# Second expert layer of a four-layer network: ring of eight sorted blocks, rows prepared in groups of eight tiles with the normalising on ScalarE

## The diff under test

The number of ring buffers for loaded and stored blocks, `RING`, goes from 4 to 8, and with it the distance at which loads are issued, from three blocks to seven. The preparation of a half is cut into three steps of two groups of eight tiles. VectorE computes the statistics of a group, with a shift of minus mean times reciprocal root, and ScalarE applies scale and shift. For the second half ScalarE does this at iterations 2, 7 and 12 of the block loop; that half's transposes and logits move to iterations 13 to 17, one row of four tiles each, and its counts from 24 to 25. The projection's bias is added in the state-space block before, in the operation that takes the forward projection out of PSUM, instead of in the expert layer. The names of the two new semaphores are left out.

```diff
--- before.py
+++ after.py
@@ -1126,7 +1126,8 @@
     dve.sem_inc(ready, 1)
 
 
-def mamba_direction(core, name, flipped, c_dram, part_dram, w, proj_dram, adds=False):
+def mamba_direction(core, name, flipped, c_dram, part_dram, w, proj_dram, bias_dram=None):
+    adds = bias_dram is None
 
     nc = core.nc
 
@@ -1162,6 +1163,8 @@
         xn, xT = sb("xn", [P, TPB, DIM]), sb("xT", [P, 2, KC, SEQ])
         u, sz = sb("u", [P, 2, CI, SEQ]), sb("sz", [P, 2, CI, SEQ])
         xd = sb("xd", [XD, SEQ])
+        if not adds:
+            bias = sb("bias", [P, DIM])
         parts = sb("parts", [P, 2, SEQ], BF16)
         e = sb("e", [P, CI, SEQ])
         rest = e[:, 0, :]
@@ -1185,7 +1188,7 @@
          out_ready, cat_ready, proj_ready, proj_read, stored, fetched, stats_ready, chain_dve, chain_act) = (sem(n) for n in names)
         c_loaded = [sem(f"c_loaded{i}") for i in range(RING)]
         block = sem.block()
-        LOADS, LATE_LOADS = 16 * 6, 16 * 4
+        LOADS, LATE_LOADS = 16 * 6, 16 * (4 if adds else 5)
 
         def time(ap):
 
@@ -1209,6 +1212,8 @@
             for dst, src in ((xproj_w, w["xproj_w"]), (out_w, w["out_w"]), (proj, proj_dram)):
                 sp.dma_start(dst[:, :, :], src.rearrange("(k p) n -> p k n", p=P)).then_inc(late_loaded, 16)
             sp.dma_start(dt_w[:, :], w["dt_w"]).then_inc(late_loaded, 16)
+            if not adds:
+                sp.dma_start(bias[:, :], row_of(bias_dram).broadcast_to([P, DIM])).then_inc(late_loaded, 16)
 
             def store_c(b):
 
@@ -1610,7 +1615,7 @@
                     own = y[:, 2 * half:2 * half + 2, :]
                     if not adds:
                         wait_from(dve, stored, 16 * b)
-                        dve.tensor_copy(own, pp).then_inc(proj_read, 1)
+                        dve.tensor_tensor(own, pp, bias[:, :].unsqueeze(1).broadcast_to([P, 2, DIM]), ALU.add).then_inc(proj_read, 1)
                     else:
                         dve.wait_ge(fetched, 16 * b + 16)
                         dve.tensor_tensor(own, pp, own, ALU.add).then_inc(proj_read, 1)
@@ -1677,18 +1682,18 @@
     row(BATCH - 1, 1, last=True, more=False)
 
 
-def mamba_layer(core, fw, bw, proj_w):
+def mamba_layer(core, fw, bw, proj_w, proj_b):
 
     nc = core.nc
     SCAN_N = fw["Alog"].shape[1]
     c_rows = nc.dram_tensor("c_rows", (2, 2, SCAN_N, SEQ), F32, kind="Internal").ap()
     part = nc.dram_tensor("part", (P, NT, DIM), F32, kind="Internal").ap()
-    mamba_direction(core, "fw", False, c_rows[0], part, fw, proj_w[0:DIM, :])
-    mamba_direction(core, "bw", True, c_rows[1], part, bw, proj_w[DIM:2 * DIM, :], adds=True)
+    mamba_direction(core, "fw", False, c_rows[0], part, fw, proj_w[0:DIM, :], proj_b)
+    mamba_direction(core, "bw", True, c_rows[1], part, bw, proj_w[DIM:2 * DIM, :])
     return part
 
 
-def expert_mlp_layer(core, router_dram, w1_dram, w2_dram, part_dram, post):
+def expert_mlp_layer(core, router_dram, w1_dram, w2_dram, part_dram, affine):
 
     nc = core.nc
     E, _, H = w1_dram.shape
@@ -1698,14 +1703,15 @@
     ROWS = BATCH // HALVES
     BLOCKS = PICKS * TILES + E - 1
     ALL = HALVES * BLOCKS
-    RING = 4
-    AT_TURN, AT_LOGITS, AT_COUNTS = 4, 6, 24
+    RING = 8
+    SUBS, STEPS = 2, 3
+    AT_NORMAL, AT_TURN, AT_COUNTS = (2, 7, 12), 13, 25
     name = "moe1"
     with ExitStack() as ctx:
         sb = lambda n, shape, dt=F32: ctx.enter_context(nc.sbuf_tensor(f"{name}_{n}", shape, dt))
         ps = lambda n, shape: ctx.enter_context(nc.psum_tensor(f"{name}_{n}", shape, F32))
         sem = Signals(nc, ctx, name)
-        joined, rows = sb("joined", [P, TILES, DIM]), sb("rows", [P, 3, DIM])
+        joined, rows = sb("joined", [P, TILES, DIM]), sb("rows", [P, 2, DIM])
         xn = sb("xn", [P, HALVES, TILES, DIM])
         xT = sb("xT", [P, KC, SEQ])
         wr = sb("wr", [P, KC, E])
...
@@ -1768,7 +1774,7 @@
                 sp.dma_start(sorted_y[h][n * P:(n + 1) * P, :], ys[:, m % RING, :]).then_inc(block_stored[m % RING], 16)
 
             fetch(0)
-            for i, v in enumerate(post):
+            for i, v in enumerate(affine):
                 sp.dma_start(rows[:, i, :], row_of(v).broadcast_to([P, DIM])).then_inc(rows_loaded, 16)
             sp.dma_start(wr[:, :, :], router_dram.rearrange("(k p) n -> p k n", p=P)).then_inc(loaded, 16)
             for k in range(KC):
@@ -1897,11 +1903,10 @@
                     turn_hidden(m - 1)
                 if m > 1:
                     down(m - 2)
-                g, step = divmod(m - AT_TURN, TPB)
-                if 0 <= g < ROWS and step == 0:
-                    turn_input(ROWS + g)
-                if 0 <= g < ROWS and step == AT_LOGITS - AT_TURN:
-                    logits(ROWS + g)
+                if AT_TURN < m <= AT_TURN + ROWS:
+                    logits(ROWS + m - AT_TURN - 1)
+                if AT_TURN <= m < AT_TURN + ROWS:
+                    turn_input(ROWS + m - AT_TURN)
                 if m == AT_COUNTS:
                     counts(1)
             turn_hidden(ALL - 1)
@@ -1938,8 +1943,26 @@
                 wait_from(act, block_stored[m % RING], 16 * (m // RING))
                 act.activation(ys[:, m % RING, :], py[:, m % 2, 0:DIM], ACT.Copy).then_inc(y_copied, 1)
 
-            for u in range(ROWS):
-                copy_input(u)
+            def normalise(h, step, sub):
+                order = STEPS * SUBS * h + SUBS * step + sub
+                act.wait_ge(stats_done, order + 1)
+                for i in range(TILES // SUBS):
+                    t = TILES // SUBS * sub + i
+                    at = TILES * h + t
+                    src = joined[:, t, :] if step < STEPS - 1 else core.X[:, at, :]
+                    to = joined[:, t, :] if step < STEPS - 1 else xn[:, h, t, :]
+                    last = act.activation(to, src, ACT.Identity, bias=core.row_rs[:, 1, at:at + 1], scale=core.row_rs[:, 0, at:at + 1])
+                    if step == STEPS - 1 and t % TPB == TPB - 1:
+                        last.then_inc(xn_ready, 1)
+                if step < STEPS - 1:
+                    last.then_inc(normal_done, 1)
+
+            for step in range(STEPS):
+                for sub in range(SUBS):
+                    normalise(0, step, sub)
+                    if step == STEPS - 1:
+                        for u in range(ROWS // SUBS * sub, ROWS // SUBS * (sub + 1)):
+                            copy_input(u)
             exp_gap(0)
             copy_block(0)
             for m in range(ALL):
@@ -1950,9 +1973,11 @@
                     copy_hidden(m - 1)
                 if m > 1:
                     take(m - 2)
-                g, step = divmod(m - AT_TURN, TPB)
-                if 0 <= g < ROWS and step == 0:
-                    copy_input(ROWS + g)
+                if m in AT_NORMAL:
+                    for sub in range(SUBS):
+                        normalise(1, AT_NORMAL.index(m), sub)
+                if AT_TURN <= m < AT_TURN + ROWS:
+                    copy_input(ROWS + m - AT_TURN)
                 if m == AT_COUNTS:
                     exp_gap(1)
             copy_hidden(ALL - 1)
@@ -1963,7 +1988,6 @@
         def _(dve):
             chain = Chain(dve, chain_dve)
             dve.wait_ge(consts, 3)
-            dve.wait_ge(rows_loaded, 16 * 3)
 
             def stats_of(tiles, own):
                 for t, tile in enumerate(tiles):
@@ -1975,31 +1999,28 @@
                 y, v, half, t = (core.row_rs[:, i, own] for i in range(4))
                 chain.mark(dve.tensor_scalar(v, core.row_mv[:, own, 1], LN_EPS, None, ALU.add))
                 rsqrt(dve, chain, y, v, half, t)
-
-            def normal(to, tile, t):
-                return dve.tensor_scalar(to, tile, core.row_mv[:, t, 0:1], core.row_rs[:, 0, t:t + 1], ALU.subtract, ALU.mult)
-
-            def prepare(h):
-                mine = slice(TILES * h, TILES * (h + 1))
-                wide = lambda i: rows[:, i, :].unsqueeze(1).broadcast_to([P, TILES, DIM])
-                xb = core.X[:, mine, :]
-                dve.wait_ge(fetched, 16 * (h + 1))
-                chain.link(dve.tensor_tensor(joined[:, :, :], joined[:, :, :], wide(0), ALU.add))
-                for again in range(2):
-                    stats_of([joined[:, t, :] for t in range(TILES)], mine)
-                    for t in range(TILES):
-                        chain.mark(normal(joined[:, t, :], joined[:, t, :], mine.start + t))
-                    chain.wait()
-                    if not again:
-                        chain.link(dve.tensor_tensor(joined[:, :, :], joined[:, :, :], wide(1), ALU.mult))
-                        chain.link(dve.tensor_tensor(joined[:, :, :], joined[:, :, :], wide(2), ALU.add))
-                chain.link(dve.tensor_tensor(xb, xb, joined[:, :, :], ALU.add))
-                dve.sem_inc(joined_free, 1)
-                stats_of([core.X[:, t, :] for t in range(mine.start, mine.stop)], mine)
-                for t in range(TILES):
```

(37 more changed lines are left out.)

## What the kernel has to compute

```python
# end of the layer 1 attention part
out = jnp.concatenate([out_fw, out_bw], axis=-1) @ proj_w.T + proj_b
mu = out.mean(-1, keepdims=True)
var = out.var(-1, keepdims=True)
return (out - mu) / jnp.sqrt(var + 1e-05) * ln_w + ln_b
...
# layer 1 feed-forward part: router_w (8, 256), w1 (8, 512, 256), w2 (8, 256, 512)
tokens = x.reshape(-1, hidden)
logits = tokens @ router_w.T
topv, topi = jax.lax.top_k(logits, K)                 # K = 2
w = jax.nn.softmax(topv, axis=-1).astype(tokens.dtype)
gate = jnp.zeros((T, n_experts), tokens.dtype).at[jnp.arange(T)[:, None], topi].add(w)
out = jnp.zeros_like(tokens)
for e in range(n_experts):
    h = jax.nn.gelu(tokens @ w1[e].T, approximate=False)
    y = h @ w2[e].T
    out = out + gate[:, e:e + 1] * y
...
x = x + _layernorm(_L1_attn_ref(_layernorm(x, axis=-1), ...), axis=-1)
x = x + _layernorm(_L1_ffn_ref(_layernorm(x, axis=-1), L1_ffn_router_w, L1_ffn_w1, L1_ffn_w2), axis=-1)
```

## The kernel as it stood

| what | before |
|---|---|
| median of 3 runs | 7050.34 us (7034.27 to 7051.7) |
| the profiled execution, its time | 7038.41 us |
| the profiled execution, its span | 7036.6 us |
| TensorE matmul busy (PE) | 4767.9 us, 68% |
| VectorE busy (DVE) | 4734.1 us, 67% |
| ScalarE busy (ACT) | 2778.3 us, 39% |
| GpSimd busy (POOL) | 2769.2 us, 39% |
| mean granted clock of TensorE | 0.843 of full speed |

### Profiler output for the unedited kernel

One profiled execution on the slowest core, in us unless ns is written; L12 is line 12 of the kernel. 1 busy time (PEld: TensorE's weight loads), 2 busy tenths in 40 slices (PEclk: granted clock), 3 DMA queues, 4 the chain that ended last, 5 costly groups with the idle time before them and its releaser, 6 DMA issues. The chain is left out here.

```text
span 7036.6 us, 67314 instructions
## 1 busy us (share of the span) xinstructions
PE 4767.9 (68%) x20004; PEld 2416.9 (34%) x20004; DVE 4734.1 (67%) x10620; ACT 2778.3 (39%) x5353; POOL 2769.2 (39%) x1955
## 2 busy tenths in 40 slices
PE   4300105989977989877988871666638888568884
PEld 2200003545533333322333331433314444334443
DVE  6799995544447999977999987002066766745556
ACT  3222221111116666636666630222214444167780
POOL 1398893000017888766878862011031111010000
PEclk7655557999989999998999995888868989789997
DMA  0100000000003444433444442011032221044430
GB/s 29 58 0 0 0 1 14 0 24 0 0 13 117 144 140 142 140 120 104 148 147 144 146 130 97 29 53 51 30 93 72 75 65 53 3 74 76 73 52 31
DMA packets 252879, 473.10 MB, mean 67 GB/s; under 512 B 33215, under 2 KB 166783, under 8 KB 252287
## 3 DMA queue, kind: packets, MB, share of 16 engines
q1 hardware_dynamic: 246398, 452.28, 22.4%
q0 software_dynamic: 6144, 16.79, 0.8%
HBM read 408.02 MB, written 60.95 MB: 67 GB/s over the span
## 5 line engine op out<-in xcount | busy, mean ns | idle before, releaser
L1562 POOL TENSOR_TENSOR bw_G<-bw_G,bw_Cs 128x1024 f32<-128x1024 f32 x256 | 611.3, 2392 | 193.6 <-DVE bw_G L1631 192.2
L1562 POOL TENSOR_TENSOR fw_G<-fw_G,fw_Cs 128x1024 f32<-128x1024 f32 x256 | 611.2, 2391 | 193.4 <-DVE fw_G L1631 192.0
L1631 DVE TENSOR_TENSOR_SCAN bw_G<-bw_dA,bw_B 128x1024 f32<-128x1024 f32 x256 | 584.8, 2284 | 32.2 <-ACT bw_dA L1414 6.6
L1631 DVE TENSOR_TENSOR_SCAN fw_G<-fw_dA,fw_B 128x1024 f32<-128x1024 f32 x256 | 584.8, 2284 | 31.0 <-ACT fw_dA L1414 5.0
L1266 PE MATMUL bw_py<-bw_G,ident 128*128 128x512 f32 x1024 | 492.6, 604 | 6.9 <-POOL bw_G L1562 5.6
L1266 PE MATMUL fw_py<-fw_G,ident 128*128 128x512 f32 x1024 | 491.6, 603 | 6.4 <-POOL fw_G L1562 5.1
L2953 DVE CUSTOM_DVE_ANT_0 causal_prob<-causal_far,causal_pscore 128x384 f32<-128x384 f32 (+3 forms) x512 | 243.7, 486 | 279.6 <-PE causal_pscore L2716 278.2
L478 PE MATMUL scan_pk<-ident,qkv 64*128 64x64 f32 x384 | 51.9, 317 | 542.9 <-ACT scan_kqv L506 509.9
L1414 ACT ACTIVATE fw_dA<-fw_delta,fw_A 128x511 f32<-128x511 f32 x512 | 334.9, 716 | 155.8 <-DVE fw_G L1631 155.3
L1414 ACT ACTIVATE bw_dA<-bw_delta,bw_A 128x511 f32<-128x511 f32 x512 | 334.9, 717 | 153.2 <-DVE bw_G L1631 152.5
L523 ACT ACTIVATE scan_seen<-scan_states 128x1024 f32<-128x1024 f32 x128 | 131.1, 1024 | 617.6 <-DVE scan_states L635 470.7
(11 more groups left out here) (483 smaller groups left out, 11756.7 us busy)
## 6 DMA issues: line engine op xcount, KB each, us to landing
fw_Cs<-c_rows SPq DMA_DIRECT2D x256, 512.0 KB, 3.7
bw_Cs<-c_rows SPq DMA_DIRECT2D x256, 512.0 KB, 3.7
lsh_stack<-lsh_query_parts SPq DMA_DIRECT2D x256, 128.0 KB, 3.1
causal_stack<-qk_parts SPq DMA_DIRECT2D x256, 128.0 KB, 7.0
lsh_others<-lsh_angles SPq DMA_DIRECT2D x64, 256.0 KB, 4.0
qk_parts<-causal_parts SPq DMA_DIRECT2D x24, 512.0 KB, 4.1
sorted_x<-scan_blank SPq DMA_DIRECT2D x2, 4992.0 KB, 24.0
moe_xs<-sorted_x SPq DMA_DIRECT2D x78, 128.0 KB, 2.2
```

The source lines that it names most:

```text
L1562: pool.tensor_tensor(G[:, s % REUSE, :, :], G[:, s % REUSE, :, :], Cs[:, s % RING, :, :], ALU.mult).then_inc(hc_ready, 1)
L1631: dve.tensor_tensor_scan(flat(G[:, s % REUSE, :, :]), flat(dA[:, s % RING, :, :]), flat(B[:, s % 2, :, :]), 0.0, ALU.mult, ALU.add).then_i ...
```

## Measured

Change in run time: -5.4%.

| what | before | after |
|---|---|---|
| median | 7042.31 us (7034.0 to 7051.7) | 6662.99 us (6656.93 to 6669.46) |
| ratio after / before | | 0.9461, 95% interval 0.9442 to 0.948 |
| span of the profiled execution | 7036.6 us | 6655.1 us |
| last sums of the layer before to first block's transposes | 187.8 us | 156.9 us |
| block loop, first to last block's transposes | 700.1 us | 353.7 us |

The kernel is 379 us faster, 76 us more than the 303 us forecast by the sum. The two stretches in the table hold 377 us of it: 31 us ahead of the loop, 346 us in it.

A forecast was written before the change was run, and what follows sets the result against it. With load waits hidden, the prediction took the block loop to be TensorE bound. It summed 7050 - 285 (load waits) - 18 - 8 (head) + 6 (ScalarE stalls) + 2 (bias) = 6747 us, range 6705 to 6790.

The forecast's parts named there:

- The cause of the wait: Second expert layer's block loop: loads issue right after an earlier block's store; transposes start 2.3 us later, after 3.1 us idle.
- The time that remains per block: Block loop without load waits: 708 - 285 = 423 us, 5.4 us a block, TensorE bound; clock decides between 5.0 and 5.8.
- The 285 us: TensorE's idle time for loads over the block loop, 284.7 us, taken off because eight blocks in flight hide each landing.
- The head: Ahead of the block loop: new preparation takes 18 us off, lost overlap of scatter issue with VectorE's preparation another 8 us.
- ScalarE's stretches in the loop: Block loop: three stretches of 16 normalisations, 6.4 us each, stall TensorE about 2 us each, giving back 6 us.
- The second half's scatter: In the block loop: ready in time, needing about 53 us from its counts while 13 blocks at 5.4 us give 70.
- The projection's bias: Moved to the layer before the expert layer, where it costs 2 us; the 4.4 us bias add in the head goes.

## Looking back

### Why the prediction was right in kind and wrong in size

The main cause of the measured 379 us is the deeper ring, by two effects. With the ring alone deepened to seven and nothing else changed, the kernel took 6654.39 us against 6662.99 us with the whole change, and the block loop fell from 700.1 to 323.6 us. TensorE's waits for loads went, and with them the half clock that followed many of them. As an estimate, 77 periods that shrink from 7.94 to 4.10 us at full clock are 296 us, and the rest of the 376 us, some 80 us, is the clock; with the waits filled by matmuls of no use and the loads as late as before, 93 us of the loop went.

- **The cause of the wait: right.** The prediction read that a load is issued right after an earlier block's store, that TensorE waits about 3 us for it in every block, and that deeper buffers hide it. After the change one load wait of 4.4 us is left in the loop.

- **The time that remains per block: this step failed.** The prediction took 708 - 285 = 423 us for the loop, 5.4 us a block, with 5.0 us as the best that the clock allows. Measured were 4.10 us a block in steady state, 323.6 us for the loop with the ring alone deepened and 353.7 us with the whole change. The subtraction kept the busy time of before, whose matmuls had run at a granted clock of 0.85. With the four-buffer ring kept and the wait filled by matmuls of no use, the clock in the loop rose to 1.00 and the loop fell by 93 us, from 700.1 to 607.2 us; so the low clock was a cost of the waiting. The Trainium skill, "TensorE: Matmul & The Clock Gate", section "HAM oscillation — how this bites in real kernels", describes a matmul loop that falls to half clock after each DMA wait. The traces here agree for most of the blocks but not for all: of 74 periods in the loop before, each with a load wait, 54 took 9.5 us or more, and 20 took 7.2 to 8.1 us. The first product took 3.60 us in one of the slow blocks and 1.98 us in the faster block before it.

- **The 285 us: the right size for a partly wrong reason.** The prediction took 285 us of load waits out of the loop. 68.4 us of them is the wait ahead of the first block, for the first scatter; only 216 us lay in the loop. What made up for it was a hand-over that the best block of before still had. There the first product starts 0.85 us after the transposes; with loads in early it starts 0.22 us after. The trace puts this gap down partly to ScalarE's copy and partly to nothing it can name, and its cause stays open. At clock 1.00 a block went from 7.94 us (the kernel with the waits filled) to 4.10 us: 3.1 us between the second product and the next transposes, which start 2.95 us after its end in the one and 0.16 us before its end in the other, 0.63 us of this hand-over, and 0.1 us besides.

- **The head, the part of the layer ahead of its block loop: right, a little small.** Forecast were 18 + 8 = 26 us, measured 31: 17 us up to the first scatter's start (129.4 to 112.8 us after the last sums of the layer before), 14 us from there to the first block (58.4 to 44.1 us). The new preparation alone, with the ring at four, gave a ratio of 0.9956, 31 us.

- **ScalarE's stretches in the loop: too small by more than a factor of three.** For each of the three stretches in which ScalarE normalises 16 tiles of the second half, 6.4 us of work and 2 us of stall were forecast. A stretch takes 7.96 us, the wait it causes 3.7 to 4.6 us, and the clock falls after it: about 7.1 us each, 21 us in all, where the prediction had 6.

- **The second half's scatter: wrong, as a result of the first miss.** The prediction held that it needs about 53 us from the counts and that 13 blocks give it 70 us. It needed 54 us, from the counts at 4499.5 us to the first transposes at 4553.6 us, but at 4.10 us the blocks between, 12 rather than 13, gave only about 50. TensorE waited 4.4 us and then worked at half clock for one block, 7 us in all.

- **The projection's bias: 2 us forecast, nothing measured.** The operation that adds it takes 679 ns at the median, as the plain copy did.

The losses by ScalarE's stretches and by the second half's scatter cancel the head's gain: the loop is 30 us longer than with the deeper ring alone. With ScalarE's normalising spread over twelve iterations of the loop, four tiles in each, and the second half's counts four iterations earlier, the loop took 325.8 us and the kernel 6633.32 us, ratio 0.9434. So the changed preparation is worth 21 us by the medians (6654.39 - 6633.32) and 28 us by the traces' two stretches, head and loop; the layers ahead of them differ by 12 us between these two traces (last sums at 4188.4 and 4200.5 us). The change as it was made shows none of it.

### What to carry to other kernels

When a periodic wait is taken off TensorE, price what remains at the clock and hand-overs of uninterrupted work, not at the busy time that the trace shows beside the wait: here that was 4.1 us a block in place of 5.4. Check the longest single wait in a group before dividing the sum over a loop, since one of 68 us stood ahead of it. Work given to an engine with spare time must come in portions smaller than its slack per iteration (2.1 us here): 16 operations in a row cost about 7 us each time, four in each of twelve iterations cost nothing that the trace shows.

### What the runs showed of the hardware that was not expected

More work on TensorE made the kernel faster: 207 us of matmuls without a use, put where it had idled for 3 us a block, cut the loop by 93 us and the kernel to 0.9885 (0.9865 to 0.9906) of its time. In the changed kernel single waits of 3.7 to 4.6 us, after full-speed work, were each followed by a first product of 3.4 to 3.8 us instead of 1.88 us. ScalarE needs 0.50 us from one 128x256 normalisation in SBUF to the next (7.96 us for 16), more than VectorE's 0.33 us (5.26 us for 16).
